# Attention and top-2 experts on one core: staging of queries and keys, of head outputs with their sums, and of the softmax maxima

### Which function is being tuned?

```python
xn = layernorm(x)
q, k, v = (heads(xn @ W) for W in (Wq, Wk, Wv))      # 16 heads, 8 columns each
q, k = rope(q), rope(k)
scores = where(causal, q @ k.T / 8 ** 0.5, -inf)      # 512 x 512 for each head and batch
attn = softmax(scores) @ v
ids, probs = top_2(relu(xn @ rw1 + rb1) @ rw2 + rb2)  # experts of each token, at most 512 tokens each
ffn = sum over the two of probs * (relu(xn @ ew1[e] + eb1[e]) @ ew2[e] + eb2[e])
out = x + attn @ Wo + ffn
```

### What does the change do?

Queries are stored with one DMA and loaded with one that reads each row three times; keys are stored and loaded with three each, the roles of the two layouts being exchanged. A group's outputs and sums go to DRAM with one DMA. From there one load brings the sums of a batch as 128 x 64, their reciprocals are stored, and loaded again with each row repeated for the eight columns of a head; another load brings the outputs. In the last batch outputs are turned on TensorE instead, scaled by VectorE with tokens on the partitions, turned back and copied. The maxima are negated and split in two bf16 halves before the turn, which takes both at once; ScalarE copies them, and one DMA places both rows. The places of these steps in the engines' programs move accordingly. The diff, cut to its core:

```diff
-    q_dram = nc.dram_tensor("q_dram", (B, DK, PARTS, HEADS, S), BF16, kind="Internal").ap()
-    k_dram = nc.dram_tensor("k_dram", (B, PARTS, DK, HEADS, S), BF16, kind="Internal").ap()
+    q_dram = nc.dram_tensor("q_dram", (B, PARTS, DK, HEADS, S), BF16, kind="Internal").ap()
+    k_dram = nc.dram_tensor("k_dram", (B, DK, PARTS, HEADS, S), BF16, kind="Internal").ap()
+    o_dram = nc.dram_tensor("o_dram", (B, HEADS, VW, S), F32, kind="Internal").ap()
+    r_dram = nc.dram_tensor("r_dram", (B, HEADS, S), F32, kind="Internal").ap()
...
-        negm = sb("negm", [16, 2, 2, P], BF16)
+        negs = sb("negs", [P, 2, 2, 16], BF16)
+        negm = sb("negm", [32, 2, P], BF16)
...
-        oT = sb("oT", [P, 2, S])
-        den = sb("den", [P, 2, S])
+        oT = sb("oT", [P, S])
+        dcomp = sb("dcomp", [P, 64])
+        rcomp = sb("rcomp", [P, 64])
+        rbc = sb("rbc", [P, S])
...
+                if w == 0:
+                    sp.dma_start(q_dram[b].rearrange("i d h n -> (d h) i n"), parts[:, 0]).then_inc(s["qk_stored"], 16)
+                else:
+                    for k in range(PARTS):
+                        sp.dma_start(k_dram[b, :, k], parts[:, 1, k, :]).then_inc(s["qk_stored"], 16)
+
+            def load_slot(b, j):
+
+
+                sp.wait_ge(s["qk_stored"], 64 * b + 64)
+                q = q_dram[b].rearrange("i d h n -> (i d) h n")[:, 4 * j:4 * j + 4, :]
+                q = q.rearrange("r (o h) n -> r o (h n)", o=1).broadcast_to([PARTS * DK, PARTS, 4 * S])
+                sp.dma_start(Q[0:MROW, j].rearrange("p h n -> p (h n)"), q).then_inc(slot_loaded[j], 16)
                 for i in range(PARTS):
-                    dst = q_dram[b, :, i] if w == 0 else k_dram[b, i]
-                    sp.dma_start(dst, parts[:, w, i, :]).then_inc(s["qk_stored"], 16)
-
-            def load_slot(b, j):
-
-
-                sp.wait_ge(s["qk_stored"], 96 * b + 96)
-                for k in range(PARTS):
-                    src = q_dram[b].rearrange("d i h n -> (d i) h n")[:, 4 * j:4 * j + 4, :]
-                    sp.dma_start(Q[k * PARTS * DK:(k + 1) * PARTS * DK, j], src).then_inc(slot_loaded[j], 16)
-                for i in range(PARTS):
-                    src = k_dram[b].rearrange("k d h n -> (k d) h n")[:, 4 * j:4 * j + 4, :]
-                    sp.dma_start(K[i:MROW:PARTS, j], src).then_inc(slot_loaded[j], 16)
+                    k = k_dram[b].rearrange("d k h n -> (d k) h n")[:, 4 * j:4 * j + 4, :]
+                    sp.dma_start(K[i * PARTS * DK:(i + 1) * PARTS * DK, j], k).then_inc(slot_loaded[j], 16)
...
-                for k in range(2):
-                    sp.dma_start(Q[MROW + k:MROW + k + 1, j].rearrange("p h (t q) -> p (h t) q", q=P),
-                                 negm[:, j % 2, k, :]).then_inc(m_loaded[j], 16)
+                sp.dma_start(Q[MROW:MROW + 2, j].rearrange("k h (t q) -> k (h t) q", q=P),
+                             negm[:, j % 2, :]).then_inc(m_loaded[j], 16)
 
             def store_o(b, j):
-
 
                 g = QUADS * b + j
                 sp.wait_ge(s["o_copied"], g + 1)
-                at_least(sp, s["out_ready"], b - 1)
-                for dst, r in ((oT, 0), (den, DK)):
-                    for h in range(4):
-                        row = (4 * j + h) * DK
-                        sp.dma_start(dst[row:row + DK, b % 2, :],
-                                     osb[VW * h + r:VW * h + r + DK, j % 2, :]).then_inc(o_stored[j % 2], 16)
+                sp.dma_start(o_dram[b, 4 * j:4 * j + 4].rearrange("h r n -> (h r) n"), osb[:, j % 2, :]).then_inc(o_stored[j % 2], 16)
...
+            def load_o(b):
+
+
+                for p in range(2):
+                    sp.wait_ge(o_stored[p], 16 * (2 * b + 2))
+                at_least(sp, s["rec_ready"], b)
+                sp.dma_start(dcomp[:], o_dram[b, :, DK].rearrange("h (a n) -> h a n", n=64)).then_inc(s["d_loaded"], 16)
+                at_least(sp, s["out_ready"], b)
+                sp.dma_start(oT[:], o_dram[b, :, 0:DK, :]).then_inc(s["o_loaded"], 16)
+
+            def store_recip(b):
+                sp.wait_ge(s["rec_ready"], b + 1)
+                sp.dma_start(r_dram[b].rearrange("h (a n) -> (h a) n", n=64), rcomp[:]).then_inc(s["rec_stored"], 16)
+
+            def load_recip(b):
+                sp.wait_ge(s["rec_stored"], 16 * b + 16)
+                at_least(sp, s["on_ready"], b)
+                src = r_dram[b].rearrange("h (o n) -> h o n", o=1).broadcast_to([HEADS, DK, S])
+                sp.dma_start(rbc[:], src).then_inc(s["rbc_loaded"], 16)
...
+                if b > 0:
+                    load_o(b - 1)
                 load_max(b, 2)
...
+                if not last:
+                    store_o(b, 0)
+                if b > 0:
+                    store_recip(b - 1)
                 if last:
+                    load_recip(b - 1)
                     sp.wait_ge(s["eo_added"], 16 * TS * E)
                     sp.wait_ge(s["part3"], 2 * B)
                     for i in range(4):
                         load_ffn(i)
                 else:
                     next_slot(b, 1)
-                store_o(b, 0)
+                    if b > 0:
+                        load_recip(b - 1)
+                load_max(b, 3)
                 if prep is not None:
                     store_parts(prep, 1)
-                load_max(b, 3)
+                if not last:
+                    store_o(b, 1)
...
-            def neg_rest(b, j):
+            def negate(b, j):
 
 
                 g = QUADS * b + j
+                dve.wait_ge(s["rowmax_done"], NA * (g + 1))
+                at_least(dve, s["mt_ready"], g - 1)
+                v.tensor_scalar(negs[:, j % 2, 0, :], rmax[:, j % 2, :], -1.0, None, ALU.mult).then_inc(s["neg_first"], 1)
                 dve.wait_ge(s["neg_first"], g + 1)
-                v.scalar_tensor_tensor(out=negm[:, j % 2, 1, :], in0=bank_misc[0:16, 0:P], scalar=-1.0, in1=negm[:, j % 2, 0, :],
-                                       op0=ALU.mult, op1=ALU.subtract).then_inc(s["negm_ready"], 1)
+                v.scalar_tensor_tensor(out=negs[:, j % 2, 1, :], in0=rmax[:, j % 2, :], scalar=-1.0, in1=negs[:, j % 2, 0, :],
+                                       op0=ALU.mult, op1=ALU.subtract).then_inc(s["neg_rest"], 1)
 
             def finish_recip(b):
-                for p in range(2):
-                    dve.wait_ge(o_stored[p], 256 * (b + 1))
-                v.reciprocal(den[:, b % 2, :], den[:, b % 2, :]).then_inc(s["rec_ready"], 1)
+                dve.wait_ge(s["d_loaded"], 16 * b + 16)
+                at_least(dve, s["rec_stored"], 16 * b)
+                v.reciprocal(rcomp[:], dcomp[:]).then_inc(s["rec_ready"], 1)
 
             def finish_norm(b):
-                dve.wait_ge(s["rec_ready"], b + 1)
-                v.tensor_tensor(oT[:, b % 2, :], oT[:, b % 2, :], den[:, b % 2, :], ALU.mult).then_inc(s["on_ready"], 1)
+                dve.wait_ge(s["o_loaded"], 16 * b + 16)
+                dve.wait_ge(s["rbc_loaded"], 16 * b + 16)
+                v.tensor_tensor(oT[:], oT[:], rbc[:], ALU.mult).then_inc(s["on_ready"], 1)
...
+            def scale_o(j):
+
+                turned = bank_a[j % 3][:].rearrange("p (t h r) -> p t h r", t=TS, h=4)
+                rec = o_rec[:].rearrange("p (t h r) -> p t h r", t=TS, h=4)
+                dve.wait_ge(s["o_turned"], j + 1)
+                at_least(dve, s["o_scaled"], j)
+                v.reciprocal(rec, turned[:, :, :, DK:DK + 1]).then_inc(s["o_recip"], 1)
+                dve.wait_ge(s["o_recip"], j + 1)
+                if j == 0:
+                    dve.wait_ge(s["eo_added"], 16 * TS * E)
+                v.tensor_tensor(otok[:].rearrange("p (t h d) -> p t h d", t=TS, h=HEADS)[:, :, 4 * j:4 * j + 4, :],
+                                turned[:, :, :, 0:DK], rec.broadcast_to([P, TS, 4, DK]), ALU.mult).then_inc(s["o_scaled"], 1)
...
-                        if a == 3 and j < 3:
-                            neg_rest(b, j + 1)
-                        elif a == 3 and not last:
-                            neg_rest(b + 1, 0)
+                        if a == NA - 1 and j < 2:
+                            negate(b, j + 2)
+                        elif a == NA - 1 and not last:
+                            negate(b + 1, j - 2)
...
+                            if j > 1 and a == 3:
+                                scale_o(j - 2)
...
-                            if (j, a) == (1, 7):
+                            if (j, a) == (1, 9):
                                 finish_recip(b - 1)
-                            if (j, a) == (1, 9):
+                            if (j, a) == ((2, 1) if last else (2, 9)):
                                 finish_norm(b - 1)
-                            if (j, a) == ((2, 6) if last else (3, 10)):
+                            if (j, a) == ((2, 6) if last else (3, 8)):
...
-            finish_recip(B - 1)
-            finish_norm(B - 1)
+            scale_o(2)
+            scale_o(3)
...
```

(103 more changed lines are left out.)

### Where does the old version spend its time?

The page is one execution under the profiler, slowest core; times in us unless marked ns, Lnnn a source line. Parts: engine busy times, 40 slices in busy tenths (PEclk is TensorE's granted clock), DMA queues, the critical chain, the costliest instruction groups (busy, mean ns, idle before and its releaser), DMA issues.

```text
span 585.2 us, 9862 instructions
## 1 busy us (share of the span) xinstructions
PE 484.4 (83%) x3365; PEld 259.2 (44%) x3365; DVE 380.3 (65%) x812; ACT 276.5 (47%) x518; POOL 263.5 (45%) x471
## 2 busy tenths in 40 slices
PE   4859979879987896798989888998899789977851
PEld 1324444444543443354456446554356446633311
DVE  4958858985776578556775767575856575548403
ACT  2434631544572555444645465554545463546520
POOL 4511200348795888663226731564236521664410
PEclk9979985967995898769799898998999898989775
DMA  5595300123223322424334424334343541333351
GB/s 148 141 270 153 102 1 2 42 62 110 54 54 76 100 78 61 114 58 128 85 83 90 98 80 131 89 70 104 96 95 72 129 123 26 69 70 85 83 137 29
DMA packets 61624, 52.65 MB, mean 90 GB/s; under 512 B 11584, under 2 KB 53236, under 8 KB 61576
## 3 DMA queue, kind: packets, MB, share of 16 engines
q1 hardware_dynamic: 53760, 48.29, 30.5%
q0 software_dynamic: 6656, 3.38, 4.5%
q10 hardware_dynamic: 1160, 0.37, 0.3%
HBM read 31.26 MB, written 19.33 MB: 86 GB/s over the span
## 4 chain that ended last, share of the span: by engine, by line
PE 46%; DVE 17%; SPq 15%; issue 8%; POOL 5%; DMA 4%; ACT 3%; POOLq 0%; DVEq 0%; ACTq 0%
PE bank L986 10%; SPq L268 7%; PE bank L974 7%; PE bank L953 6%; PE bank L1021 5%; DVE rmax L478 5%; DVE den L493 4%; PE bank L909 4%; POOL ffn_rows L714 3%; PE bank L934 3%; SPq L244 3%; PE bank L1014 3%; PE bank L955 3%; DMA Q<-negm 2%; SPq L241 1%
## 5 line engine op out<-in xcount | busy, mean ns | idle before, releaser
L478 DVE TENSOR_REDUCE rmax<-bank 128x1 f32<-128x384 f32 (+3 forms) x352 | 214.3, 636 | 135.1 <-PE bank L955 129.8
L830 ACT ACTIVATE probs<-bank 128x512 f32<-128x512 f32 x320 | 185.9, 598 | 215.0 <-PE bank L974 212.1
L726 POOL TENSOR_SCALAR_AFFINE_SELECT probs<-probs 128x256 f32<-128x256 f32 (+1 forms) x320 | 125.6, 472 | 223.7 <-ACT probs L830 221.6
L953 PE MATMUL bank<-K,Q 72*128 72x512 bf16 (+3 forms) x512 | 148.5, 331 | 11.0 <-DVE rmax L478 10.8
L974 PE MATMUL bank<-Q,K 74*128 74x512 bf16 (+3 forms) x512 | 132.6, 323 | 19.1 <-DMA Q<-negm 15.8
L986 PE MATMUL bank<-probs,vaug 128*32 128x512 f32 (+3 forms) x1024 | 98.2, 508 | 11.9 <-POOL probs L726 11.9
L955 PE MATMUL bank<-maskb,identb 128*128 128x128 bf16 x512 | 107.6, 237 | 0.0
L974 PEld LDWEIGHTS bank<-Q,K 74*128 74x128 bf16 x512 | 44.9, 103 | 93.5 <-issue 67.7
L698 POOL DMA_INDIRECT slot_rows<-xrow,slot x64 | 64.1, 1002 | 14.9 <-issue 14.9
L953 PEld LDWEIGHTS bank<-K,Q 72*128 72x128 bf16 x512 | 54.0, 106 | 35.9 <-DVE rmax L478 21.1
L955 PEld LDWEIGHTS bank<-maskb,identb 128*128 128x128 bf16 x512 | 55.1, 108 | 17.5 <-issue 4.8
(11 more groups left out here) (110 smaller groups left out, 417.1 us busy)
## 6 DMA issues: line engine op xcount, KB each, us to landing
Q<-q_dram SPq DMA_DIRECT2D x96, 96.0 KB
K<-k_dram SPq DMA_DIRECT2D x96, 96.0 KB
q_dram<-parts SPq DMA_DIRECT2D x24, 128.0 KB
k_dram<-parts SPq DMA_DIRECT2D x24, 128.0 KB
ffn_rows<-probs SPq DMA_DIRECT2D x9, 256.0 KB, 4.4
slot_rows<-probs SPq DMA_DIRECT2D x8, 264.0 KB, 6.5
dsp<-slot_rows SPq DMA_DIRECT2D x8, 264.0 KB, 2.9
res<-in_L_attn_x_dram SPq DMA_DIRECT2D x8, 256.0 KB, 2.9
```

Of the source, the lines that this page charges most:

```text
L478: v.tensor_reduce(rmax[:, j % 2, :].rearrange("p (h t) -> p h t", t=TS)[:, heads[0]:heads[-1] + 1, qt], bank_a[n % 3][:, 0:len(heads) * ke ...
L726: p.affine_select(out=tile, in_=tile, compare_op=ALU.is_ge, fill=0.0, base=0, pattern=pattern, channel_multiplier=-1).then_inc(s["probs_ma ...
L830: a.activation(probs[:, j % 2, u * 512:(u + 1) * 512], bank_b[u % 2][:], ACT.Exp, scale=SCALE).then_inc(s["exp_done"], 1)
L953: t.matmul(bank[:, i * keys:(i + 1) * keys], Q[0:MROW, j, h, qt * P:(qt + 1) * P], K[0:MROW, j, h, 0:keys], start=True, stop=False)
```

### How fast was the old version?

| what | before |
|---|---|
| median of 3 runs | 587.58 us (584.69 to 588.94) |
| the profiled execution's own time | 587.22 us |
| its span in the profile | 585.2 us, 9862 instructions |
| TensorE busy | 484.4 us, 83% |
| VectorE busy | 380.3 us, 65% |
| ScalarE busy | 276.5 us, 47% |
| GpSimd busy | 263.5 us, 45% |
| chain that ended last, by engine | PE 46%, DVE 17%, SPq 15%, issue 8%, POOL 5%, DMA 4%, ACT 3% |
| hardware queue of SyncE | 53760 packets, 48.29 MB |

### What was expected?

TensorE, busy about 85 to 90 per cent where the change acts, otherwise waits for the maxima's DMA and VectorE's banks. Terms 9 + 9 + 5 - 4 + 3, about 22, with the freed queue 24 us less: 563 us, between 548 and 577.

### What happened to the run time?

The kernel now needs 7.4% less time.

| | before | after |
|---|---|---|
| median | 586.47 us (584.69 to 588.94, 4 runs) | 542.06 us (540.28 to 547.97, 4 runs) |
| the profiled execution's span | 585.2 us | 546.1 us |
| TensorE busy | 484.4 us, 83% | 479.8 us, 88% |
| VectorE busy | 380.3 us, 65% | 365.0 us, 67% |
| chain that ended last | PE 46%, DVE 17%, SPq 15% | PE 56%, POOL 16%, DVE 10%, SPq 1% |

The ratio of after to before is 0.9258, with a 95% interval of 0.9176 to 0.9339: 44 us less. The execution profiled of after was its slowest of four, so the two traces differ by 39.1 us only.

The account below looks back on a forecast made before the run.

Parts of the forecast that it names:

- both mechanisms: In the body: fewer issues on SyncE's queue, 8 to 10 us won; shorter reciprocal on VectorE, 4 to 6 us.
- the waits named in the trace taken as a ceiling for the body: TensorE's waits between 90 and 550 us: 15.8 us for the negated maxima's DMA, 10.8 for VectorE to free a bank.
- Most of the queue's time is slack: SyncE's queue: about 24 us less per batch of some 60, mostly slack today; 8 to 10 of 15.8 us won.
- Half of VectorE's 20 us counts, 4 to 6 of them over waits already seen: Body's seven reciprocals, 3.35 to 0.42 us each: VectorE gives back 20 us; half the stretch holding TensorE counts, 4 to 6.
- Two small operations ahead of the turn, 3 to 5 us lost: VectorE, ahead of the maxima's turn: two small operations for the negation, 32 times, take back 3 to 5 us.
- Eight issues less before the first scores, 3 us: At the first loads of slots: fewer by eight issues, giving 3 us.
- The end, 9 us: After the last output copy: projection starts some 4.5 us later, near 570.7 instead of 579.61, 9 us less.
- The way to the other side: Sums' DRAM round trip, four DMAs, holds VectorE and max loads 3 us a batch: 595 us; chance of slower 0.05.

### Why was the prediction wrong?

**The outcome.** 24 us less was forecast, 563 us between 548 and 577; it became 542.1 us, 44 us less. The direction was right and both mechanisms are at work, but the size in the body was wrong, and matmul time was left out. Two things together made the body's gain: issues taken off SyncE's queue (with the earlier negation of the maxima, which goes with them), and a reciprocal of 3.35 us on VectorE in seven batches cut to 0.54. With the issues and the old way of the maxima put back the kernel took 559.3 us, with a long reciprocal alone put back 552.8, with both 579.4: 37.3 us over after, where the two alone come to 28. The intervals are about 1% wide to either side, so the excess of some 9 us is loose; by the ratios to before, measured beside each, the costs are 12, 7 and 33 us, and the bodies of one profiled execution each grew by 13.3, 9.7 and 30.7.

The body of the run with both is as long as that of the kernel before (417.6 and 416.9 us), but in the sum only: without experts it is 153.0 us against 162.5, with experts 264.6 against 254.4. So the runs show that a full queue and a long reciprocal cost what the body had gained; they do not rebuild the kernel before batch by batch. What the remaining 9.5 us of gain in the batches without experts came from is open, and the way of the sums through DRAM, which all these runs have, may cost something of its own in the others.

**The step that failed: the waits named in the trace taken as a ceiling for the body.** I took two waits, for the DMA of the maxima (15.8 us) and for a free bank (10.8 us), and counted about half of each: 8 to 10 us for the queue, 4 to 6 for VectorE, less 3 to 5 for new work, so 10 net. The body's gain was 30 us: 19.4 in TensorE's idle time, where 10 were counted, and 10.6 in matmul time, where nothing was. Almost all of the named waits went, 20.8 of 26.6 us, not half; the wait for GpSimd's masked probabilities grew by 6.9 instead. And they never showed the matmuls that ran slow beside them: TensorE's busy time in the body fell by 10.6 us, only some 2 us of it from the turn of the maxima in bf16 (9.6 us became 7.5 over the kernel).

In the stretch without experts the granted clock rose from 0.82 to 0.90, a mix over time of full speed (2.4 GHz) and half (1.2 GHz), and there busy time fell from 139.2 to 130.0 us; with the issues put back it was 134.9 us at a clock of 0.87, with the long reciprocal alone 129.5 at 0.91. In the batches with experts the clock was 0.95 before and after, and busy time fell by 1.4 us only. In one batch of before the clock was 1.00 while work was dense, fell to 0.50 just before 176 us, while TensorE stood for 2.3 us, and came back at about 189; a score matmul over 512 columns took 0.38 us ahead of it and 0.59 to 0.61 in it. The Trainium skill, "TensorE: Matmul & The Clock Gate", Part 1, has the clock follow how busy TensorE has been; the trace agrees: the fall comes in the first of two stalls, the return after dense work. The prediction had no term for this. In the same batch of after the clock fell too, at about 175 us, after short waits of TensorE only, none over 0.6 us, and came back 7 us later. That the clock is a result of the stalls, and not a cause by itself, was not tested apart.

**"Most of the queue's time is slack".** Right for any one part, wrong for the sum. With the output stores alone in eight issues the kernel took 547.3 us, with 30 issues instead of 20 for queries and keys alone 542.2, with the old way of the maxima alone 546.4: against after's 542.1, with runs from 540 to 548, none of the three is a clear loss. All three together took 559.3 us. The profiled bodies agree: 386.5, 386.4 and 389.2 us alone against after's 386.9, and 400.2 with all three. The queue's issues fill 35% of the body after and 75% before; they filled 59% in the first of these runs, 73% with all three.

In a full queue the finished maxima wait for their issue: 4.0 us in one stall of before (ready at 169.1, issued at 173.2), 5.3 us in the run with all three. But that wait alone is no loss. Added up over the 32 groups from the traces it was 128 us before, 52 after and 118 with all three, and also 126 with the output stores alone in eight issues, whose body was no longer than after's. What differed was how often the maxima landed after TensorE wanted them: it waited for their DMA for 15.8 us before, 1.2 after, 18.0 with all three and 7.0 with the output stores alone. The way of the maxima bears on it: in the batch looked at they were finished 3.8 us after the start of their turn before, and 2.1 us after the start of their negation, which now comes ahead of the turn, after. The loss with all three lay in the batches without experts (156.0 us against 143.5) and hardly in the others (244.2 against 243.5). The Trainium skill, "DMA: Bandwidth & Descriptors", "Anatomy of one DMA", says that DMA engines do not wait on semaphores, the issuing sequencer does; the trace agrees: while SyncE waited from 166.0 to 169.6 us for a store to land, it issued nothing, and the next load went out at 169.56.

**Half of VectorE's 20 us counts, 4 to 6 of them over waits already seen.** With a queue of few issues the long reciprocal cost 10.7 us, a little under half of its 23.4. With the full queue it cost 20.1. In the profiled executions all of this lies in the batches with experts: 20.4 us more there, and 3.0 less in the others. The waits there grew about as they did with few issues: TensorE stood at the turn of the maxima for 9.6 us, where it had not before, and for 8.6 us more with few issues. What was new was matmul time, 10.4 us more (221.0 to 231.4, the clock from 0.97 to 0.92), where with few issues it was 1.4 us less. So the excess lies in slower matmuls, for which the prediction had no term. A full queue also brings the sums late, which delays VectorE's row maxima by the landing and by the 3.35 us (VectorE stood for 2.06 us before one long reciprocal of before); but it waited for sums about as long with the full queue alone (8.2 us) as with both (9.0), so this does not explain the excess. All this rests on one execution of each kernel.

**Two small operations ahead of the turn, 3 to 5 us lost.** The wait is there, the loss is not: TensorE stood at the turn for 9.9 us over the kernel with the new way and for 2.1 with the old way alone put back, but the kernel took 542.1 us with the new and 546.4 with the old. Between before and after the matmuls' wait there for VectorE went from 12.7 us to 9.4. The new operations take 0.21 and 0.19 us, the one that they replace took 0.27.

**Eight issues less before the first scores, 3 us.** Not seen: v of batch 0 was copied at 109.6 us before and at 111.8 after, and at 109.6 to 110.7 in the other profiled kernels.

**The end, 9 us.** Right: from the last output copy to the projection it was 14.1 us and became 3.4, 10.7 less; the last stretch as a whole became 11.3 us shorter. The 3.4 us had been forecast as 5.1, a little too long.

**The way to the other side**, the round trip of the sums holding the queue and VectorE for 3 us a batch: the hold is there, 3.6 us on the queue in the batch shown, but the maxima still landed in time. TensorE waited for them once, for 1.2 us.

### What carries over to other kernels?

When one queue issues nearly everything, its slack is spent jointly: here no one part of the relief was worth a clear amount, and the three together 17 us. Neither its fill nor the time for which finished work stands before its issue is a price by itself (59% and 126 us cost nothing in the body, 73% and 118 us cost 13); compare when the data land with when the engine asks for them. Two delays that feed the same engine are not to be priced one by one; a long operation cost twice as much (20 against 11 us) in a full queue, and the traces have the difference in slower matmuls. When stalls go from a busy TensorE, add a term for matmuls that run faster, read from the difference between the same matmul in a dense stretch and after a gap (0.38 and 0.6 us here).

### What was not expected of the hardware?

- A reciprocal on VectorE took 3.35 us for 512 columns of float32, 0.54 us for 64 and 0.26 us for 16, while a product of two tiles over 512 columns took 0.68 to 0.72 us. From 64 to 512 columns the reciprocal grew by 6.3 ns a column; the whole product is 1.3 to 1.4 ns a column.
- An issue of 128 rows to DRAM took 0.35 us, less than one of the eight 8-row copies within the chip's buffers before, 0.66 us: 0.35 in place of 5.3 us for a group's outputs.
- Three loads of keys to every third row took 2.3 us to issue, three loads of the same bytes to 24 neighbouring rows each 1.35 us.
